# Layer 3 gathers 11 tiles per four blocks of nodes, and the wide layers' own rows are turned into the sums' PSUM area

### What is the reference?

```python
def _gcn_conv(x, src, dst, norm, w, b, n):       # norm = dinv[src] * w * dinv[dst], own rows with weight 2
    h = x @ w
    msg = norm[:, None] * h[src]
    return jax.ops.segment_sum(msg, dst, num_segments=n) + b

h = jnp.maximum(_layernorm(x, axis=-1), 0.0)
x = x + _L0_gnn_ref(h, edge_index, edge_weight, w0, b0, w1, b1, w2, b2, w3, b3)   # relu between layers
h = jnp.maximum(_layernorm(x, axis=-1), 0.0)
x = x + _L1_gnn_ref(h, edge_attr_16, Ws, Wa, weight, w_comp, src, dst, edge_type_90)
```

### What was edited?

It has two parts. In layer 3 the unit of work is a group of four blocks (2,500 nodes). A group has 11 tiles of 128 consecutive edges, counted from the group's first edge, and each tile is compared only with the one or two blocks that a table names. One gather is issued per tile, and DVE and ACT work once per group. The lists for these 1,408 slots are made in setup (the begin of every group) and in the first 16 blocks of layer 0, together with a test that all edges fit. In the wide layers the own rows, the bias and the edges' sums go to one PSUM area with two buffers, the weights are halved in setup, and ACT's Relu reads PSUM with a scale of 2; the doubled copy on ACT and the addition on DVE are gone, and the sums are cut into six pieces instead of five.

```diff
+GT = 11
+GN = UNROLL * BN
+GROUPS = NB // UNROLL
+ROOM = GT * P
+TILE_BLOCKS = ((0, 1), (0, 2), (0, 2), (0, 2), (1, 2), (1, 2), (2, 2), (2, 2), (2, 2), (3, 1), (3, 1))
+HOT_AT = [sum(n for _, n in TILE_BLOCKS[:k]) * BP for k in range(GT + 1)]
+FIRST_TILES = 6
...
# setup
-                        for q in range(NQ):
+                        for q in range(NQ + 1):
                             pool.indirect_dma_start(
                                 out=runs[:, q, :], out_offset=None, in_=dst_rows,
...
-                        act.copy(scal[:, :, W0_:W0_ + G].rearrange("p b g -> p g b"), w[:, :, :])
+                        act.mul(scal[:, :, W0_:W0_ + G].rearrange("p b g -> p g b"), w[:, :, :], 0.5)
...
# layer 0, GpSimd, ahead of its gathers
+                        for tile, tab in ((lanes_i[0], dst_tab), (lanes_i[1], src_tab), (lanes_w, w_tab)):
+                            pool.indirect_dma_start(
+                                out=tile[:, :], out_offset=None, in_=tab.rearrange("(a e) -> a e", a=1),
+                                in_offset=bass.IndirectOffsetOnAxis(ap=begin_i[0:GROUPS, NQ:NQ + 1], axis=1)
+                                ).then_inc(s_gl, 16)
...
# wide layers, vector
-                                ins = dve.tensor_scalar(oh[:, b.par, at[g]:at[g + 1]], nodes[:, lo:hi],
-                                                        sc[:, b.slot, D0 + g:D0 + g + 1], sc[:, b.slot, W0_ + g:W0_ + g + 1],
-                                                        ALU.is_equal, ALU.mult)
+                                ins = dve.tensor_scalar(
+                                    oh[:, b.par, at[g]:at[g + 1]].rearrange("e (c p) -> e c p", c=COLS),
+                                    nodes_cp[:, :, lo // COLS:hi // COLS], sc[:, b.slot, D0 + g:D0 + g + 1],
+                                    sc[:, b.slot, W0_ + g:W0_ + g + 1], ALU.is_equal, ALU.mult)
...
-                                for lo, hi, bank in ((0, HALF // COLS, 0), (HALF // COLS, BP, 512)):
-                                    ins = dve.tensor_tensor(
-                                        hidT[:, t.par, :, lo:hi],
-                                        p_sum[:, bank:bank + (hi - lo) * COLS].rearrange("f (p c) -> f c p", c=COLS),
-                                        ownT[:, t.par, :, lo:hi], ALU.add)
...
# wide layers, the own rows' load on the queue of SyncE
-                                    sp.wait_ge(s_turn, b.n - (UNROLL - 1))
+                                    sp.wait_ge(s_mm, b.n - (UNROLL - 1))
...
# wide layers, tensor
+                BANKS = ((0, 3), (3, COLS))
...
+                        def group(b):
                             hold(pe, s_own[b.slot], (b.round + 1) * (PARTS + 16))
                             for c in range(COLS):
+                                k = int(c >= BANKS[1][0])
+                                at_c = (c - BANKS[k][0]) * P
+                                pe.matmul(p_sum[:, b.par, k, at_c:at_c + BP], own[:, b.slot, c * H:(c + 1) * H],
+                                          ident[0:BP, 0:BP], is_transpose=True, start=at_c == 0, stop=False)
+                            for k, (lo, hi) in enumerate(BANKS):
+                                pe.matmul(sum_bank(b.par, k), bias9[:, layer, :], roots[:, b.slot, lo * BP:hi * BP],
+                                          start=False, stop=False)
                             hold(pe, s_oh, b.n + 1)
                             hold(pe, s_g[b.slot], (b.round + 1) * 16 * G)
-                            parts = ((1, 1, HALF, BN), (0, 0, 0, HALF), (1, 0, HALF, SPAN[0][1]),
-                                     (0, 1, SPAN[1][0], HALF), (1, 2, SPAN[2][0], BN))
...
+                            for g, (lo, hi) in enumerate(SPAN):
+                                width = (hi - lo) // COLS
+                                for k, (first, last) in enumerate(BANKS):
+                                    mm = pe.matmul(sum_bank(b.par, k, lo // COLS, hi // COLS), rows[:, b.slot, g, :],
+                                                   oh[:, b.par, at[g] + first * width:at[g] + last * width],
+                                                   start=False, stop=g == G - 1)
                             mm.then_inc(s_mm, 1)
...
# wide layers, scalar
-                            act.mul(ownT[:, b.par, :, :], chunks(p_own), 2.0).then_inc(s_twice, 1)
...
+                                for k, (first, last) in enumerate(BANKS):
+                                    ins = act.activation(hidT[:, t.par, first:last, :], sum_bank(t.par, k), ACT.Relu,
+                                                         scale=2.0)
...
# layer 3, GpSimd
+                    def step(r):
+                        hold(pool, s_ix, r.n + 1)
+                        if r.from_(UNROLL):
+                            hold(pool, s_oh, (r.n - (UNROLL - 1)) * 2)
+                        for k in range(GT):
+                            pool.indirect_dma_start(
+                                out=rows[:, r.slot, k, :], out_offset=None, in_=yn_tab,
+                                in_offset=bass.IndirectOffsetOnAxis(ap=idx[:, r.slot, k:k + 1], axis=0)
+                                ).then_inc(s_g[r.slot], 16)
...
# layer 3, tensor
+                        for u in range(UNROLL):
+                            if u in (0, 2):
+                                hold(pe, s_oh, r.n * 2 + (1 + u // 2))
+                            held = [k for k, (lo, n) in enumerate(TILE_BLOCKS) if lo <= u < lo + n]
+                            for k in held:
+                                at = HOT_AT[k] + (u - TILE_BLOCKS[k][0]) * BP
+                                mm = pe.matmul(acc[0:BP, r.par, u, 0:BC], oh[:, r.par, at:at + BP], rowx[:, r.par, k, :],
+                                               start=k == held[0], stop=k == held[-1])
...
# layer 3, scalar
+                        for k, (lo, n) in enumerate(TILE_BLOCKS):
+                            ins = act.activation(oh[:, r.par, HOT_AT[k]:HOT_AT[k + 1]], nodes[:, lo * BP:(lo + n) * BP], ACT.Abs,
+                                                 scale=-1.0, bias=sc[:, r.slot, k, 0:1])
+                        ins.then_inc(s_far, 1)
+                        hold(act, s_far, r.n + 1)
+                        act.activation(oh[:, r.par, :], oh[:, r.par, :], ACT.Relu, scale=-1.0, bias=ones[:, 0:1]).then_inc(s_hot, 1)
```

More of the change, by code:

```diff
@@ L96, in back, with run_steps @@
     def back(self, k):
-        return Step(self.i, self.c - k)
+        return Step(self.i, self.c - k, self.end)
     def has(self):
-        return not self.static or 0 <= self.n < NB
+        return not self.static or 0 <= self.n < self.end
     def from_(self, k):
         return not self.static or self.n >= k
-def run_steps(eng, step, ahead=0, drain=0, head=HEAD):
+def run_steps(eng, step, ahead=0, drain=0, head=HEAD, end=NB):
     for t in range(head):
-        step(Step(0, t))
-    with eng.Fori(head // UNROLL, NB // UNROLL - (1 if ahead else 0)) as i:
+        step(Step(0, t, end))
+    with eng.Fori(head // UNROLL, end // UNROLL - (1 if ahead else 0)) as i:
         for c in range(UNROLL):
-            step(Step(i, c))
-    for t in range(NB - (UNROLL if ahead else 0), NB + drain):
-        step(Step(0, t))
+            step(Step(i, c, end))
+    for t in range(end - (UNROLL if ahead else 0), end + drain):
+        step(Step(0, t, end))
 def hold(eng, sem, value):
@@ L447, in _ @@
                                                 ALU.mult, ALU.add))
+                        c(dve.tensor_scalar(first[:, NQ:NQ + 1], part[:, :], float(GN), None, ALU.mult))
                         dve.wait_ge(s_hb, 1)
-                        for q in range(NQ):
+                        for q in range(NQ + 1):
                             c(dve.tensor_scalar(below[:, :], p_head[:, 0:ET], first[:, q:q + 1], None, ALU.is_lt))
@@ L472, in _ @@
                         after_centred(0)
-                        dve.wait_ge(s_runs, 16 * NQ)
+                        dve.wait_ge(s_runs, 16 * (NQ + 1))
                         c(dve.tensor_copy(runs_f[:, :, :], runs[:, :, :]))
-                        for q in range(NQ):
+                        for q in range(NQ + 1):
                             c(dve.tensor_scalar(below[:, 0:EP], runs_f[:, q, :], first[:, q:q + 1], None, ALU.is_lt))
@@ L850, in build, with general_path @@
         general_count = {"visits": 0, "in": 0, "before": 0, "after": 0, "from": 0, "rows": 0, "chain": 0}
-        def general_path(name, width, target, before, after, tab=None, dots=False):
+        def general_path(name, width, target, before, after, tab=None, dots=False, flag=covered_i):
             before = before + [(target[N:N + EP, :], X[:, 0:width])]
@@ L954, in _ @@
                     def _(pe):
-                        with pe.If(uncovered(pe)):
+                        with pe.If(uncovered(pe, flag)):
                             with pe.Fori(0, ET) as t:
@@ L974, in _ @@
                     def _(dve):
```

(124 more changed lines are left out.)

451 lines of the change are left out of this document (263 added, 188 removed).

### What did one profiled run look like?

How to read it: one execution, slowest core, us unless ns; L and a number is a source line. 1 busy time by engine, 2 the same in 40 slices (tenths; PEclk the granted TensorE clock), 3 DMA queues, 4 the chain that set the end, 5 groups by cost and what they waited for, 6 DMA issues and landing times. The chain is left out here.

```text
span 3539.6 us, 79976 instructions
## 1 busy us (share of the span) xinstructions
PE 2688.1 (76%) x17203; PEld 2269.6 (64%) x17203; DVE 2271.4 (64%) x5478; ACT 1517.5 (43%) x4527; POOL 2467.0 (70%) x2473
## 2 busy tenths in 40 slices
PE   1448888888999999989999999634334347777776
PEld 0438888887788888868888887533333336566665
DVE  8964445444666666655555555355566568888887
ACT  3104444444344433333333333455555535555555
POOL 1637777775777777757777777577777757777776
PEclk9999999999999999999999999755555559999999
DMA  5223333333777777755555555211111111111111
GB/s 106 56 61 85 90 92 93 95 90 99 192 202 201 202 203 204 205 164 135 136 135 136 139 135 135 45 18 17 18 18 18 18 16 17 17 16 17 16 17 17
DMA packets 296155, 325.02 MB, mean 92 GB/s; under 512 B 173243, under 2 KB 199624, under 8 KB 296047
## 3 DMA queue, kind: packets, MB, share of 16 engines
q1 hardware_dynamic: 192409, 191.86, 20.3%
q0 software_dynamic: 78208, 80.61, 14.7%
q10 hardware_dynamic: 25494, 52.07, 3.8%
HBM read 193.78 MB, written 131.30 MB: 92 GB/s over the span
## 5 line engine op out<-in xcount | busy, mean ns | idle before, releaser
L1046 POOL DMA_INDIRECT l_rows<-t,l_idx x960 | 954.3, 994 | 421.5 <-issue 343.3
L1046 POOL DMA_INDIRECT l_rows<-y_narrow,l_idx x960 | 932.0, 971 | 353.9 <-issue 266.5
L1285 PE MATMUL l_acc<-l_rowx,l_oh 128*125 128x80 f32 x1920 | 381.7, 354 | 488.0 <-DVE l_s L1239 442.6
L1563 PE MATMUL l_p_sum<-l_oh,l_rows 128*128 128x315 f32 (+4 forms) x3200 | 706.0, 367 | 4.5 <-DMA l_rows<-t,l_idx 4.2
L1285 PEld LDWEIGHTS l_acc<-l_rowx,l_oh 128*125 128x125 f32 x1920 | 337.2, 261 | 533.8 <-issue 532.5
L1046 POOL DMA_INDIRECT rl_rows<-h_and_dot,rl_idx x480 | 488.0, 1017 | 171.1 <-issue 138.7
L1598 ACT ACTIVATE l_ownT<-l_p_own 128x625 f32<-128x625 f32 x320 | 222.1, 694 | 827.8 <-DVE l_hiddenT L1515 737.6
L1515 DVE TENSOR_TENSOR l_hiddenT<-l_p_sum,l_ownT 128x310 f32<-128x310 f32 (+1 forms) x640 | 279.7, 478 | 446.7 <-PE l_p_sum L1563 441.5
L1563 PEld LDWEIGHTS l_p_sum<-l_oh,l_rows 128*128 128x128 f32 x3200 | 500.6, 191 | 101.7 <-issue 7.7
L1193 DVE TENSOR_TENSOR l_rowx<-l_rows,l_scalars 128x240 f32<-128x240 f32 x320 | 131.0, 409 | 480.4 <-DMA l_rows<-y_narrow,l_idx 456.5
L1503 DVE TENSOR_SCALAR l_oh<-nodes,l_scalars 128x360 f32<-128x360 f32 (+2 forms) x960 | 431.3, 503 | 12.3 <-ACT l_scalars L1592 12.3
(11 more groups left out here) (194 smaller groups left out, 4029.3 us busy)
## 6 DMA issues: line engine op xcount, KB each, us to landing
l_own<-t SPq DMA_DIRECT2D x320, 280.0 KB
t<-l_post SPq DMA_DIRECT2D x160, 280.0 KB
t<-l_post ACTq DMA_DIRECT2D x160, 280.0 KB
l_rows<-y_narrow,l_idx POOLq DMA_INDIRECT x960, 2.4
l_rows<-t,l_idx POOLq DMA_INDIRECT x960
l_own<-t SPq DMA_DIRECT2D x320, 32.5 KB
rl_rows<-h_and_dot,rl_idx POOLq DMA_INDIRECT x480, 2.5
h_and_dot<-l_h SPq DMA_DIRECT2D x40, 166.0 KB
```

Of the source, the lines that this page charges most:

```text
L1046: pool.indirect_dma_start(out=rows[:, b.slot, g, :], out_offset=None, in_=tab, in_offset=bass.IndirectOffsetOnAxis(ap=idx[:, b.slot, g:g + ...
L1285: mm = pe.matmul(acc[0:BP, t.par, 0:BC], oh[:, t.slot, g, :], rowx[:, t.par, g, :], start=g == 0, stop=g == G - 1)
L1563: mm = pe.matmul(p_sum[:, out_at:out_at + hi - lo], rows[:, b.slot, g, :], oh[:, b.par, oh_at:oh_at + hi - lo], start=k < 2, stop=k > 2)
```

### What were the times without the change?

| | us |
|---|---|
| time, median of three runs (3534.35 to 3544.5) | 3534.36 |
| the profiled execution's own time | 3541.74 |
| its span in the profile | 3539.6 |
| PE busy | 2688.1 (76%) |
| POOL busy | 2467.0 (70%) |
| DVE busy | 2271.4 (64%) |
| ACT busy | 1517.5 (43%) |

### Faster or slower?

The kernel now needs 1.6% less time.

The changed kernel takes 3480.93 us (median of four runs, 3472.25 to 3488.59), beside 3536.37 us of the kernel before in the same session: 55.4 us less, ratio 0.9838 with a 95% interval of 0.9809 to 0.9868. Its profiled execution has a span of 3470.4 us; it is the fastest of its four, and that of the kernel before lies 5 us above its median, so the two traces differ by 69.2 us and not by 55.4.

What follows compares the result with a forecast made beforehand. GpSimd's gathers were taken to bound layer 3 and TensorE the wide layers. From 3534 us, less 51 (gathers) and 26 (sums), plus 8 (drain) and 9 (setup and layer 0), came 3474 us, range 3440 to 3512.

Steps and rivals of the forecast that it cites:

- TensorE bounds the wide layers, and the short piece is what can be saved: Wide layers: TensorE works without gaps; an instruction costs at least 0.11 us, and the old sums' 50-column piece lies under that.
- The size of it, 0.08 us in each of 320 blocks or 26 us, and its place: Wide layers' sums on TensorE: six new pieces take 1.91 us a block for 1.99, 26 us less over 320 blocks.
- Layer 3 saves 40 gathers of 1.27 us each, 51 us: Layer 3, bound by GpSimd: 440 gathers for 480, each about 1.27 us from start to start, 51 us less.
- The drain, 8 us more for the last group's products behind its last gather: End of layer 3: the last group's one-hot products, one after its last gather, add about 8 us.
- Setup and layer 0, 9 us more for the added search column, list gathers and short instructions: Setup and layer 0: one search column, three list gathers and some 30 short VectorE instructions add about 9 us.
- The strongest way to a slower kernel, own rows that come late in each of 320 blocks: Wide layers: late own-row loads make TensorE wait 0.4 us a block, giving 3628 us; no chance of its own was given.

### Why was the prediction right in its sum and wrong in four of its terms?

The forecast was 3474 us (3440 to 3512), faster with a chance of 0.89; the kernel took 3480.93 us for 3536.37. The larger part of the gain lies in the two wide layers, where TensorE is the bound: 36.0 us between their first and last sum in the traces, 40.8 us when that part of the change ran alone. Its main cause is that the edges' sums no longer have a piece of 50 columns: taking that piece alone out of the kernel before gave 42.4 us. In the changed kernel some 27 us can be put down to it, and some 8 us to the new order of instructions in layer 2. Most of the rest comes from 440 gathers in layer 3 for 480, where 30 us were saved in the traces of 51 expected, because VectorE's instructions hold up the gathers. By the medians this rest is smaller, 55.4 - 40.8 = 15 us, since the traced execution of the changed kernel is its fastest. That the sum came so close is partly luck: too much was expected of layer 3 and too little of the other stages.

**TensorE bounds the wide layers, and the short piece is what can be saved: right.** The reason given was that an instruction costs at least about 0.11 us, since ten with only 16 columns took 1.11 us, and so two passes of 50 columns are too short. The kernel before with its sums cut at column 360 instead of 310, which removes that piece and nothing else, took 3498.6 us for 3541.0. With ScalarE's and VectorE's dropped work put back into the changed kernel the time was 3485.1 us and the blocks stayed at 4.10 and 4.05 us. These two runs rule out that the dropped copy or addition made the gain. Nor did the dropped waits: from 950 to 2180 us of the span TensorE waited 14.1 us in all before and 13.3 after, most of it once, at layer 2's entry.

**The size of it, 0.08 us in each of 320 blocks or 26 us, and its place: mis-sized.** Layer 1's block went from 4.185 to 4.10 us, which is the 0.08 forecast, but layer 2's went to 4.05: 160 x 0.085 + 160 x 0.133 = 35 us. Nor did the sums' own segment shrink in layer 1, as the forecast had it; it stayed at 1.99 us (in layer 2 it went from 2.07 to 1.99). The distances between starts of TensorE's instructions in layer 1's sums show why (ns, one block of each trace, whose sum is within 6 ns of all others; two passes per piece):

```
before       columns   315      310       50      160      260
             ns      268 268  260 263   46 110  203 139  218 219     sum 1994
after        columns   216      144      285      190      156      104
             ns      287 185  125 122  243 240  160 160  136 132   92 109     sum 1991
cut at 360   columns   265      360      210      260
             ns      225 224  302 303  177 178  222 219              sum 1850
```

At 0.85 ns a column the 50- and 160-column pieces would take 357 ns and took 498, so the short piece cost 141 ns. The 104-column piece costs only 24 ns over its 177. But the first instruction behind the bias products takes about 100 ns more to the next start (287 for 184), and this instruction was a product before (211 for 109), whose segment therefore fell from 1.19 to 1.11 us. This delay was moved, not removed. In layer 2 the order gives more: the sums used to come right behind the 16-column products, and their first instruction took 348 ns for 268; now the own rows come there, and theirs takes 139 for 110. That is some 50 ns in each of 160 blocks, or 8 us; it is read from the distances, and no run changes the order alone.

The Trainium skill, "TensorE: Matmul & The Clock Gate", section "LDWEIGHTS (loading the stationary operand)", states that a load takes its columns divided by 1.2 in ns; by estimate 104 ns for 125 columns. The trace agrees as far as it shows: the products with 16 columns start 109 ns apart.

**Layer 3 saves 40 gathers of 1.27 us each, 51 us: the step that failed.** The count was right and the bound was right, but the time of a gather was taken as constant. The gathers' stretch fell from 607.5 us to 577.8, by 30. From start to start a gather took 1.268 us before and 1.316 after, and 439 x 0.048 = 21 us is what is missing. The change also makes VectorE's instructions longer: the weighting is two instructions of 480 and 400 elements, about 0.6 us each, back to back, and the additions have 320 elements for 80. Of 424 gathers in the steady part of the stage, those that ran beside no VectorE instruction took 0.946 us. The 38 that lay mainly under the weighting took 0.32 us more each (12.0 us together), and the 29 under the addition to X 0.27 us more (7.8 us). All of them together lost 27.6 us, for 9.3 us of 461 gathers before. With the weighting cut to one column of five and the additions to one block of four, the mean gather fell from 1.011 to 0.959 us, the stretch to 554.8 us and the kernel to 3451.6 us. That stretch is 52.7 us below the one of the kernel before, the 51 us of the forecast.

The Trainium skill, "SBUF — State Buffer", section "Who interferes with whom", states that a VectorE instruction with two SBUF inputs contends with a GpSimd instruction that reads SBUF, and that reductions never do. The traces agree in kind: the weighting and the addition to X have two SBUF inputs, and behind the stage's first five gathers none, before or after, took over 0.03 us more than the undisturbed 0.944 without such an instruction beside it. The 36 gathers of the changed kernel that had reductions but no such instruction beside them lost 0.05 us together. How much a gather loses depends on where in its course the VectorE instruction falls: the addition to X, 0.49 us long, cost 0.27 to 0.29 us where it began 0.52 to 0.54 us after the gather, and nothing where it ended within the gather's first 0.12 us.

**The drain, 8 us more for the last group's products behind its last gather: mis-sized.** It was 2.9 us more. The 8.24 us of products are there, but VectorE does the norm of the group before in the same time.

**Setup and layer 0, 9 us more for the added search column, list gathers and short instructions: wrong.** Layer 1's first sum came 2.5 us earlier. Layer 0's first row gather came only 0.8 us later: GpSimd had been idle for 41 us before it in the kernel before, and the three list gathers now lie mostly in that time. Its 480 row gathers then took 610.2 us for 614.6, first to last. They took 610.2 to 611.5 us in the three traces with the changed layer 0 and 614.6 to 619.0 in the three without. Why they are shorter no run shows, nor why the unchanged relation layer is 2.7 us shorter; it took 642.5 to 644.6 us in the four experiments, for 646.2 in the kernel before.

**The strongest way to a slower kernel, own rows that come late in each of 320 blocks: it didn't happen.** From 950 to 2180 us of the span TensorE waited once for the loads of a block (the own rows and what the bias products read), 10.9 us at layer 2's entry, where it had waited 11.4 us before.

The errors, +21 us in layer 3 against -10, -5 and -11.5 in the wide layers, the drain and the front, cancel in part, which is why the sum fell so close. One reading stays open: the changed kernel's runs scatter over 16 us, those of the wide part alone over 3 and those with VectorE's instructions in layer 3 cut over 6. The kernel with the dropped work put back has the same layer 3 and its gathers took 582.3 us for 577.8, so part of the scatter is probably the changing overlap of gathers and VectorE instructions; none of the changed kernel's longer executions was traced.

### What carries over to other kernels?

Where a stage is bound by gathers on GpSimd, their time isn't a constant of the count: batching VectorE's work into longer instructions with two SBUF inputs lengthens the gathers beside them, and such work is better kept short. Where TensorE is the bound, count the short pieces before counting columns: here 50 columns cost 141 ns over their columns and 104 columns 24; moving one cut from column 310 to 360 gave as much as the rewrite of the wide layer. Work taken from an engine that isn't the bound gave no time in the wide layers, but 29 us (23 in the traces) in layer 3, where it had held up the engine that is.

### What was not expected of the hardware?

Two VectorE instructions in a row with two SBUF inputs (1.15 us) stretch a gather instruction from 0.94 to as much as 1.42 us. In the wide layers the same kind of effect went the other way: with the addition and the contiguous comparisons gone, the mean gather fell from 0.989 to 0.945 us in layer 1, and that was worth nothing, since TensorE is the bound there. It stayed at 0.948 us with the addition put back, whose second input was one broadcast value, so the comparisons' new form or the SBUF operand of the old addition made the difference; no run parts the two.

The first matrix instruction behind the two bf16 bias products takes about 100 ns more to the next start, whether it is a product (211 ns for 109) or a sum (287 for 184), and so does the last one ahead of them (203 for 106). Whether the type or the products' nine rows make it, no run parts. TensorE's granted clock was 0.5 (1.2 of 2.4 GHz) in layer 3 both before and after, although a group's instructions went from 24 to 38. Between the gathers that cost nothing, since they are the bound.
